# Inverse square roots of the head norms: from GpSimd to VectorE, in three batches

### What is the reference?

```python
def _rmsnorm(t):
    return t * jax.lax.rsqrt(jnp.mean(t * t, axis=-1, keepdims=True) + EPS)
...
q = _rmsnorm(q)
k = _rmsnorm(k)
scale = HEAD_DIM ** (-0.5)
scores = jnp.einsum('bhnd,bhmd->bhnm', q, k) * scale
attn = jax.nn.softmax(scores, axis=-1)
out = jnp.einsum('bhnm,bhmd->bhnd', attn, v)
...
x = x + _L0_xattn_ref(_layernorm(x, axis=-1), ctx_2048, L0_xattn_Wq, L0_xattn_Wk, L0_xattn_Wv)
x = x + _L0_ffn_ref(_layernorm(x, axis=-1), L0_ffn_gate_w, L0_ffn_w_gate, L0_ffn_w_up, L0_ffn_w_down)
```

### What was edited?

The Newton steps move from GpSimd's list to VectorE's (`newton_steps`). Each is written with three operations instead of four or three, six for a batch. The four items form three batches: key tile 0, q, and key tiles 1 and 2 together, so their guess is one instruction over both and waits for both sums. VectorE's list and ScalarE's list are reordered around it.

```diff
--- before.py
+++ after.py
@@ -61,6 +61,7 @@
     OUT_GROUPS = [range(0, 4), range(4, 6), range(6, 7), range(7, HG)]
 
     ITEMS = [("k", 0), ("q", 0), ("k", 1), ("k", 2)]
+    BATCHES = [range(0, 1), range(1, 2), range(2, 4)]
     ROWS = [N if kind == "q" else MT[t][1] for kind, t in ITEMS]
     CASES = [(0, 0), (0, 1), (1, 0)]
     RAW, RAW_LATER = 7, 2
@@ -131,7 +132,7 @@
         stats_x, mv_x, rstd_xb = sb("stats_x", [N, 6]), sb("mv_x", [N, 2]), sb("rstd_xb", [N, 2])
         sq = [sb(f"sq{i}", [P, H, HV]) for i in range(2)]
         ms, guess, rinv = [sb(name, [P, len(ITEMS), H]) for name in ("ms", "guess", "rinv")]
-        nt = [sb(f"nt{i}", [P, H]) for i in range(3)]
+        nt = [sb(f"nt{i}", [P, 2, H]) for i in range(3)]
         proj_bytes = nc.sbuf_base - proj_base
         proj.close()
         sb, _ = tensors(ctx)
@@ -330,25 +331,6 @@
             nc.gpsimd.memset(top_s[:, TOP_K:TOP_K + 1], -1.0).then_inc(consts, 1)
             nc.gpsimd.memset(top_s[:, TOP_K + 1:8], -2.0).then_inc(consts, 1)
 
-            for p in range(len(ITEMS)):
-                v, y, done = ms[:, p, :], guess[:, p, :], 7 * p
-                pool.wait_ge(guess_made, p + 1)
-
-                wait(pool, rinv_made, p)
-                for k in range(2):
-
-                    nc.gpsimd.tensor_tensor(nt[0][:, :], v, y, ALU.mult).then_inc(newton, 1)
-                    pool.wait_ge(newton, done + 4 * k + 1)
-                    nc.gpsimd.tensor_tensor(nt[1][:, :], nt[0][:, :], y, ALU.mult).then_inc(newton, 1)
-                    pool.wait_ge(newton, done + 4 * k + 2)
-                    nc.gpsimd.tensor_scalar(nt[0][:, :], nt[1][:, :], -0.5, 1.5, ALU.mult, ALU.add).then_inc(newton, 1)
-                    pool.wait_ge(newton, done + 4 * k + 3)
-                    if k == 0:
-                        nc.gpsimd.tensor_tensor(nt[2][:, :], nt[0][:, :], y, ALU.mult).then_inc(newton, 1)
-                        pool.wait_ge(newton, done + 4)
-                        y = nt[2][:, :]
-                    else:
-                        nc.gpsimd.tensor_tensor(rinv[:, p, :], nt[0][:, :], y, ALU.mult).then_inc(rinv_made, 1)
             layer_scale(rstd_hb, var_h, rstd_h)
 
         CONSTS_SQ, CONSTS_Q, CONSTS_V, CONSTS_TOP = 5, 6, 8, 12
@@ -376,9 +358,10 @@
                 nc.scalar.activation(sq[p % 2][0:rows, :, 0:HD], kq_bank[0:rows, p, :].rearrange("p (h d) -> p h d", d=HD),
                                      ACT.Square, scale=float(HD) ** -0.5).then_inc(sq_made, 1)
 
-            def rsqrt_guess(p):
-                sc.wait_ge(sums_made, p + 1)
-                nc.scalar.activation(guess[:, p, :], ms[:, p, :].bitcast(I32), ACT.Exp, scale=GUESS_SCALE,
+            def rsqrt_guess(b):
+                items = slice(BATCHES[b].start, BATCHES[b].stop)
+                sc.wait_ge(sums_made, items.stop)
+                nc.scalar.activation(guess[:, items, :], ms[:, items, :].bitcast(I32), ACT.Exp, scale=GUESS_SCALE,
                                      bias=guess_bias[:, :]).then_inc(guess_made, 1)
 
             def part_hi(p):
@@ -454,12 +437,11 @@
             value_weights_hi(1)
             part_hi(0)
             squares(2)
+            part_hi(1)
+            squares(3)
+            evacuate(0, 0)
             rsqrt_guess(2)
-            squares(3)
-            part_hi(1)
-            evacuate(0, 0)
             evacuate(0, 1)
-            rsqrt_guess(3)
             part_hi(2)
             sc.wait_ge(consts, CONSTS_Q)
             evacuate(1, 1)
@@ -541,9 +523,29 @@
                     dve.wait_ge(consts, CONSTS_SQ)
                 nc.vector.tensor_reduce(ms[0:rows, p, :], sq[p % 2][0:rows, :, :], AX.X, ALU.add).then_inc(sums_made, 1)
 
+            def newton_steps(b):
+
+                items, done = slice(BATCHES[b].start, BATCHES[b].stop), 5 * b
+                v, y = ms[:, items, :], guess[:, items, :]
+                n0, n1, n2 = [nt[i][:, 0:len(BATCHES[b]), :] for i in range(3)]
+                dve.wait_ge(guess_made, b + 1)
+                wait(dve, rinv_made, b)
+                nc.vector.tensor_tensor(n0, v, y, ALU.mult).then_inc(newton, 1)
+                dve.wait_ge(newton, done + 1)
+                nc.vector.scalar_tensor_tensor(n1, n0, -0.5, y, ALU.mult, ALU.mult).then_inc(newton, 1)
+                dve.wait_ge(newton, done + 2)
+                nc.vector.scalar_tensor_tensor(n2, n1, 1.5, y, ALU.add, ALU.mult).then_inc(newton, 1)
+                dve.wait_ge(newton, done + 3)
+                y = n2
+                nc.vector.tensor_tensor(n0, v, y, ALU.mult).then_inc(newton, 1)
+                dve.wait_ge(newton, done + 4)
+                nc.vector.scalar_tensor_tensor(n1, n0, -0.5, y, ALU.mult, ALU.mult).then_inc(newton, 1)
+                dve.wait_ge(newton, done + 5)
+                nc.vector.scalar_tensor_tensor(rinv[:, items, :], n1, 1.5, y, ALU.add, ALU.mult).then_inc(rinv_made, 1)
+
             def normed(p):
                 rows = ROWS[p]
-                dve.wait_ge(rinv_made, p + 1)
+                dve.wait_ge(rinv_made, [p in items for items in BATCHES].index(True) + 1)
 
                 wait(dve, p_hi_made, p - 1)
                 wait(dve, p_lo_made, p - 1)
@@ -631,15 +633,18 @@
                     dve.wait_ge(xt_done, 1)
                     nc.vector.tensor_copy(xt[:, :, :].rearrange("p k t -> p (k t)"), v_bank[:, 0, 0:KT * N]).then_inc(xt_made, 1)
             sums(0)
+            newton_steps(0)
+            normed(0)
             sums(1)
-            normed(0)
+            part_lo(0)
+            newton_steps(1)
             value_weights_lo(0)
-            part_lo(0)
+            normed(1)
             sums(2)
-            normed(1)
             value_weights_lo(1)
             part_lo(1)
             sums(3)
+            newton_steps(2)
             normed(2)
             dve.wait_ge(consts, CONSTS_Q)
             evacuate(1, 0)
```

### What did one profiled run look like?

How to read it: one execution, slowest core, us unless ns; L and a number is a source line. 1 busy time by engine, 2 the same in 40 slices (tenths; PEclk the granted TensorE clock), 3 DMA queues, 4 the chain that set the end, 5 groups by cost and what they waited for, 6 DMA issues and landing times.

```text
span 157.7 us, 2325 instructions; the slowest of 8 cores (153.9 to 157.7 us)
## 1 busy us (share of the span) xinstructions
PE 146.3 (93%) x871; PEld 98.3 (62%) x871; DVE 124.9 (79%) x148; ACT 100.9 (64%) x119; POOL 17.3 (11%) x50
## 2 busy tenths in 40 slices
PE   6377999978999989999999999999999999999992
PEld 2113357756755537777777777777777777777782
DVE  0079627869999378999998989989898989899331
ACT  3054246859578868999494949587795949490210
POOL 1062048871000010000000000000000000000000
PEclk9999999999999999999999999999999999999999
DMA  5799999998149999778999999999999992000001
GB/s 101 165 343 298 280 337 326 345 351 316 69 127 337 297 268 328 254 254 295 285 310 314 322 351 337 345 351 341 337 349 335 339 360 108 0 0 4 0 0 52
DMA packets 7396, 39.14 MB, mean 248 GB/s; under 512 B 942, under 2 KB 1782, under 8 KB 3162
## 3 DMA queue, kind: packets, MB, share of 16 engines
q1 hardware_dynamic: 7386, 39.00, 75.8%
HBM read 38.79 MB, written 0.20 MB: 247 GB/s over the span
## 4 chain that ended last, share of the span: by engine, by line
PE 80%; POOL 6%; DMA 4%; DVE 3%; ACT 3%; issue 2%; SPq 1%; POOLq 0%; ACTq 0%
PE g_bank L934 19%; PE u_bank L934 19%; PE y_bank L955 18%; PE acc_bank L832 4%; DMA x_in_sb<-in_x 4%; PE s_bank L815 4%; PE kq_bank L749 3%; PE at_bank L945 2%; POOL nt L340 2%; PE kq_bank L760 2%; DVE xhat L623 2%; PE kq_bank L779 2%; POOL nt L342 2%; PE at_bank L849 1%; PE tr_bank L798 1%
## 5 line engine op out<-in xcount | busy, mean ns | idle before, releaser
L534 DVE TENSOR_TENSOR w_lo<-raw,w_hi 128x2048 fp32r<-128x2048 f32 x33 | 74.5, 2283 | 0.1
L367 ACT ACTIVATE w_hi<-raw 128x2048 fp32r<-128x2048 f32 x30 | 55.4, 1915 | 0.0
L504 ACT ACTIVATE a_hi<-at_bank 128x400 fp32r<-128x400 f32 x11 | 5.5, 505 | 24.7 <-PE at_bank L945 24.7
L955 PE MATMUL y_bank<-w_hi,a_hi 128*100 128x512 f32 x40 | 15.8, 395 | 0.0
L955 PE MATMUL y_bank<-w_hi,a_lo 128*100 128x512 f32 x40 | 15.7, 394 | 0.0
L955 PE MATMUL y_bank<-w_lo,a_hi 128*100 128x512 f32 x40 | 15.7, 393 | 0.0
L934 PE MATMUL u_bank<-w_hi,h_hi 128*100 128x512 f32 x44 | 14.3, 406 | 0.0
L934 PE MATMUL g_bank<-w_hi,h_hi 128*100 128x512 f32 x44 | 13.8, 394 | 0.3 <-ACT h_hi L487 0.3
L420 ACT ACTIVATE probs<-s_bank 128x400 f32<-128x400 f32 (+1 forms) x24 | 11.7, 504 | 3.3 <-PE s_bank L815 1.5
L934 PE MATMUL u_bank<-w_lo,h_hi 128*100 128x512 f32 x44 | 13.7, 393 | 0.0
L934 PE MATMUL g_bank<-w_hi,h_lo 128*100 128x512 f32 x44 | 13.7, 392 | 0.0
(11 more groups left out here) (142 smaller groups left out, 218.3 us busy)
## 6 DMA issues: line engine op xcount, KB each, us to landing
raw<-in_w_moe SPq DMA_DIRECT2D x33, 1024.0 KB, 10.8
w_k<-in_w_kqv SPq DMA_DIRECT2D x4, 256.0 KB, 6.9
w_q<-in_w_kqv SPq DMA_DIRECT2D x4, 256.0 KB, 6.9
w_v<-in_w_kqv SPq DMA_DIRECT2D x2, 512.0 KB, 9.4
c_t<-in_ctx_t SPq DMA_DIRECT2D x4, 180.5 KB, 6.7
x_in_sb<-in_x SPq DMA_DIRECT2D x1, 200.0 KB
out<-x SPq DMA_DIRECT2D x2, 100.0 KB
id<-in_eye SPq DMA_DIRECT2D x1, 64.0 KB, 6.3
```

The costliest lines, as they stand in the source:

```text
L367: nc.scalar.activation(part(u, 0)[:, :, :], raw[raw_index(u)][:, :, :], ACT.Copy).then_inc(hi_made, 1)
L504: nc.scalar.activation(a_parts[j % 2][0][:, :, :].rearrange("p k t -> p (k t)"), at_bank[:, j % 2, 0:FT * N], ACT.Copy).then_inc(a_hi_made, 1)
L534: nc.vector.tensor_tensor(part(u, 1)[:, :, :], raw[raw_index(u)][:, :, :], part(u, 0)[:, :, :].bitcast(F32), ALU.subtract).then_inc(lo_mad ...
L955: last = nc.tensor.matmul(y_bank[0:N, :], a_parts[j % 2][a][:, f, :], part(u, b)[:, f, :], start=(j == 0 and f == 0 and n == 0), stop=(j = ...
```

### How long did it take before?

| what | us |
|---|---|
| median time, 3 runs | 159.53 (159.42 to 160.48) |
| span of the profiled execution, core 7 | 157.7 (the other cores 153.9 to 156.1) |
| TensorE busy, whole span | 146.3 |
| VectorE / ScalarE / GpSimd busy, whole span | 124.9 / 100.9 / 17.3 |
| TensorE busy from 28.00 to 36.00 | 6.34 |
| VectorE busy from 28.00 to 36.00 | 6.47 |
| GpSimd's Newton steps of q, first start to last end | 23.68 to 27.96 |
| GpSimd's Newton steps of key tile 1 | 28.11 to 33.09 |
| GpSimd's Newton steps of key tile 2 | 33.23 to 36.23 |
| first guess of one item, ScalarE | 0.32 |

### What was predicted before the run?

TensorE is the chain from the first scores, which VectorE's list now delays: its items, less 0.3 for overlap, sum to 9.9 us, so `kn` of key tile 1 starts 1.9 later, unabsorbed; 161.4 us, range 160.0 to 162.7.

### Did it help?

The edit cost 1.0% of the run time.

The changed kernel takes 161.24 us (median of 11 runs, 160.31 to 161.95), the kernel before 159.96 us beside it (11 runs). The ratio is 1.010, with an interval of 1.0065 to 1.0135: 1.6 us slower (1.0 to 2.2); the two medians lie 1.3 us apart. The prediction was 161.4 us. Disturbed runs are left out of every ratio here.

The account below looks back on a forecast made before the run.

Parts of the forecast that it names:

- the start of the first attention scores: TensorE is the chain from 36.19 us to the end; the first scores' start counts, moving to about 38.1.
- twelve small operations: Newton steps of q and of the batched key tiles on VectorE: 0.23 to 0.25 each, 1.4 and 1.5 for six.
- the guess waits for the last sum and is handed over twice: In VectorE's list after the last sum: the guess with its hand-overs, 0.4 us, ahead of the batched Newton steps.
- nothing behind `kn` of key tile 1 absorbs the delay: Behind `kn` of key tile 1 TensorE is busy throughout, so the 1.9 us delay stays.
- 9.9 us from the low part of key tile 0 to `kn` of key tile 1: VectorE's back-to-back list from 25.10, less overlap; `kn` starts at 35.0 instead of 33.12, 1.9 later.
- the one for overlap: Some 0.3 us taken off the sum of VectorE's list for overlapping ends of operations.
- slower by over 1%: Outcome for the whole kernel's time, chance 0.60; within 1% had 0.32, faster by over 1% 0.08.
- The other side: Small VectorE operations cheap, value weights hidden in waits: TensorE's 1.73 idle disappears, 157.8 us; faster by over 1% had 0.08.

### Why was the prediction right?

**What bounds the kernel.** The prediction took the start of the first attention scores as what counts, since TensorE is busy from there to the end. That held: they start at 37.75 us instead of 36.19, and from them to the experts' first transposes the median core takes 21.68 us instead of 21.65. On two cores, the slowest among them, this stretch is 0.5 us longer, by a gap in TensorE's work for which the profile names no cause.

**The main cause.** VectorE works through its list in order, and the change made that list the chain up to the scores. From the low part of key tile 0 to the normalised key tile 1 (`kn`) it takes 9.61 to 9.63 us on every core, against 8.02 on the slowest core before (7.06 to 8.04 over the eight). Of the 1.59 us, 1.00 is the place of one operation: the first half of the value weights' low part, 1.22 us long, was moved from ahead of an item that waits for ScalarE to behind it. VectorE idles 1.90 us in the old place and does the work later, on the chain. With that one line put back and everything else kept as changed, the stretch took 8.61 us and the kernel 159.93 us, a ratio to the kernel before of 1.0019 (0.9985 to 1.0052), where the changed kernel has 1.010 (1.0065 to 1.0135).

**The Newton steps themselves.** The prediction added twelve small operations to VectorE's chain, 1.4 us for q and 1.5 for the pair of key tiles. They took 1.23 (1.35 where the next item depends on them) and 1.56. With them replaced by one copy a batch the stretch fell by 2.48 us and the ratio to 0.9933, so they do lie on the chain. Up to the first scores they were still no net cost by themselves: with VectorE's and ScalarE's lists as in the kernel before, and each item its own batch, the stretch took 7.99 us, as long as with GpSimd. GpSimd's steps looked expensive, 4.28 us for q (23.68 to 27.96) and 4.98 for key tile 1 (28.11 to 33.09), but VectorE had other work meanwhile, and its idle time behind them was 1.11 and 1.45 us. With the steps on VectorE and the old lists 2.56 us of waiting went away and 2.70 us of work took its place.

Behind the first scores it is otherwise. GpSimd refined key tile 2 from 33.23 to 36.23 in the kernel before, and VectorE worked up to the `kn` that needs it, without waiting for another engine:

```profile
34.91 0.76 DVE L564 TENSOR_TENSOR k_stack<-kn,k_stack 128x512 f16<-128x512 f32 x1
35.70 0.43 DVE L568 COPY k_stack<-k_stack 128x1024 f16<-128x1024 f16 x1
36.27 0.69 DVE L550 TENSOR_TENSOR kn<-kq_bank,rinv 105x512 f32<-105x512 f32 x1
```

With six operations of its own for key tile 2 in VectorE's list, this `kn` came 4.21 us after that of key tile 1 instead of 3.15, and the stretch from the first scores to the experts took 22.69 us instead of 21.65. With the lists of the kernel before, the ratio was 1.0023 (0.9998 to 1.0048).

**The batch of the last two key tiles.** The prediction counted its cost: the guess waits for the last sum and is handed over twice (0.4 forecast, 0.42 of VectorE's idle time measured), and six operations on 64 columns take 0.26 instead of 0.225 each, start to start. Together the batch costs 0.62 us up to the scores, 8.61 against 7.99. What the prediction did not see is that the batch saves behind them the 1.03 us that the steps of key tile 2 would cost on VectorE: with one batch an item, `kn` of key tile 2 comes 4.2 us after that of key tile 1 instead of 3.0, ScalarE waits 0.99 us for it, and TensorE 0.9 in the middle of the scores. The prediction said that nothing behind `kn` of key tile 1 absorbs the delay, and carried it to the end unchanged. For the median core of the changed kernel that is true, because of its batch, and not in general.

**The size.** The forecast was 9.9 us from the low part of key tile 0 to `kn` of key tile 1, 1.9 us more than before; measured were 9.61 and 1.56. The term that was too small is the one for overlap: 0.3 was taken off because neighbouring operations overlap, but together the overlaps are 0.58, as each large independent operation starts 0.07 to 0.09 before the end of the one ahead, as `kn` at 28.50 against the end of the 1.22 us operation at 28.59, and the last Newton operation of q is overlapped as well. A sum over a dense list should be made from start to start.

That the time of 161.24 us lies so close to the forecast of 161.4 is in part luck. The forecast added 1.9 us to a median of three runs, 159.53 us; beside the changed kernel the kernel before measured 159.96 us. And the effect of 1.6 us is not the 1.56 of the path alone. The slowest core's span grew by 1.95 us (157.50 to 159.45, means over runs), while the part of the time that lies outside of the spans fell from 2.12 to 1.78 us; the forecast had neither. Nor is it settled that the kernel is slower by over 1%, to which it gave 0.60: the ratio of 1.010 lies on that bound.

**The other side.** It was said that at best TensorE's 1.73 us of idle time before the scores vanishes, for 157.8 us. With no Newton steps at all TensorE did not wait there, but it did wait 1.0 us ahead of the transposes of q, for a ScalarE move that stands behind the batched guess, and the ratio was 0.9933, 1.05 us faster. An idle gap is a bound for the gain, and a reordered list can open another.

**What stays open.** Why the time outside of the spans is 0.33 us shorter is not known. Without GpSimd's steps it was 1.73 to 1.83 us in every run with six VectorE operations for a batch, and 1.97 to 2.08 with one copy for a batch, against 2.06 to 2.17 before. It closes most of another difference: with the old lists the two stretches add to 1.0 us more than before and the times give 0.4 (0 to 0.8), but with 0.33 taken off, 0.7 lies inside that interval. Also open is TensorE's gap of 0.5 us in the attention, which the changed kernel has on cores 4 and 6 and the kernel before on none.

### What carries over to other kernels?

When work moves to an engine that is already dense, compare it with that engine's idle time behind the old place, not with the length of the work there: 9.3 us on GpSimd were worth 2.6 us on VectorE, and the steps of key tile 2, which VectorE had not waited for, cost 1.0 us behind the first scores when the steps moved with the old lists. In an in-order list, first look for the item that waits for another engine and keep work that is ready ahead of it: here one such swap was worth 1.0 of the 1.6 us. And judge a batch by its last member's reader as well as by its first: it made one result later by 0.62 us and the next one sooner by as much, and the second mattered more, by 0.4 us.

### What did the runs show of the hardware?

In the kernel before, the same GpSimd operation on 32 columns took 0.25 us or up to 1.82 us. The timeline of core 7:

```profile
23.68 1.37 POOL L340 TENSOR_TENSOR nt<-ms,guess 128x32 f32<-128x32 f32 x1 [1.67 <-ACT guess L381]
...
25.10 0.69 DVE L564 TENSOR_TENSOR k_stack<-kn,k_stack 128x512 f16<-128x512 f32 x1 [0.17 <-ACT k_stack L397]
25.12 0.78 POOL L342 TENSOR_TENSOR nt<-nt,guess 128x32 f32<-128x32 f32 x1
...
28.00 0.69 DVE L550 TENSOR_TENSOR kn<-kq_bank,rinv 100x512 f32<-100x512 f32 x1 [1.11 <-POOL rinv L351]
...
28.11 1.82 POOL L340 TENSOR_TENSOR nt<-ms,guess 128x32 f32<-128x32 f32 x1
...
28.61 1.22 DVE L609 TENSOR_TENSOR w_lo<-w_v,w_hi 128x1024 fp32r<-128x1024 f32 x1
...
30.01 1.14 POOL L342 TENSOR_TENSOR nt<-nt,guess 128x32 f32<-128x32 f32 x1
...
33.23 0.25 POOL L340 TENSOR_TENSOR nt<-ms,guess 128x32 f32<-128x32 f32 x1
```

The long ones end about 0.1 us after a VectorE operation with two SBUF inputs: at 25.05 behind the low part of the value weights at 24.94 (it starts at 23.72), at 25.90 behind 25.79, at 29.93 behind 29.83, at 31.15 behind the low part of q at 31.04. The one at 33.23, beside a VectorE operation that reads PSUM and SBUF, is not lengthened. The Trainium skill, page "SBUF — State Buffer", section "SBUF: two separate sides", states this as an exclusive lock on a port pair that the two engines share, which a VectorE operation with two SBUF inputs or in a two-port mode contends for with GpSimd; whichever starts first has it for the whole instruction. The trace agrees on the lock. It differs on who comes first: the operation at 28.11, which would have ended at 28.36 with its free length of 0.25, was held although the VectorE operation behind whose end it ends starts at 28.61 by the record, and the one at 23.68 was held by an operation recorded at 23.72. Why was not tested.

VectorE's own small operations have nearly fixed lengths: 0.19 us for 32 columns and 0.23 for 64, the two-operand and the three-operand form alike. The Trainium skill, page "VectorE: DVE Perf Modes", section "The TRN2 errata — SBUF-src ops pay a fixed extra latency per instruction", gives (N+151)/0.96 ns for an fp32 `tensor_tensor` of N columns; worked out from it, as an estimate, that makes 0.191 and 0.224 us here, and the trace agrees. From start to start a dependent step took 0.225 us for 32 columns and 0.26 for 64, so two key tiles in one batch cost 0.26 us a step instead of twice 0.225.
